# Weighted values on 32-column strips, centred norms, and another split of the turned weights

**Profile.** One profiled execution on the slowest core, in us unless ns is written; L12 is line 12 of the kernel. 1 busy time (PEld: TensorE's weight loads), 2 busy tenths in 40 slices (PEclk: granted clock), 3 DMA queues, 4 the chain that ended last, 5 costly groups with the idle time before them and its releaser, 6 DMA issues.

```text
span 967.5 us, 21927 instructions
## 1 busy us (share of the span) xinstructions
PE 693.3 (72%) x6162; PEld 647.6 (67%) x6162; DVE 647.5 (67%) x1944; ACT 392.0 (41%) x997; POOL 502.6 (52%) x626
## 2 busy tenths in 40 slices
PE   2799999999999999999300000002999999999900
PEld 1689899898989889898200000002999999999900
DVE  5788888888888888887662222225667666666658
ACT  1355555555555555555300000001555555555500
POOL 0555454555455454555127777774555555555510
PEclk9999999999999999999655555555999999999965
DMA  2000111110101166100001111111222222222269
GB/s 64 26 5 27 37 59 36 58 36 34 57 31 30 36 209 142 34 2 2 0 12 54 52 52 52 52 52 47 71 76 77 78 76 76 76 76 76 66 226 309
DMA packets 71586, 62.44 MB, mean 65 GB/s; under 512 B 16514, under 2 KB 65156, under 8 KB 71556
## 3 DMA queue, kind: packets, MB, share of 16 engines
q1 hardware_dynamic: 43680, 30.20, 10.8%
q0 software_dynamic: 8704, 17.91, 5.6%
q10 hardware_dynamic: 19172, 13.98, 4.6%
HBM read 30.46 MB, written 31.60 MB: 64 GB/s over the span
## 4 chain that ended last, share of the span: by engine, by line
PE 71%; issue 10%; POOL 8%; DVE 6%; DMA 2%; DVEq 1%; ACT 1%; POOLq 0%; SPq 0%
PE pair_ps L1132 13%; PE av_ps L1007 12%; POOL routed L476 8%; PE pair_ps L987 5%; PE s_ps L965 4%; PE s_ps L977 4%; PE s_ps L1122 4%; PE s_ps L1121 4%; PE s_ps L1123 4%; PE av_ps L1003 3%; PE misc_ps L1031 2%; PE misc_ps L1038 2%; PE misc_ps L1108 2%; PE misc_ps L1072 2%; PE misc_ps L1074 1%
## 5 line engine op out<-in xcount | busy, mean ns | idle before, releaser
L488 POOL DMA_INDIRECT expert_out<-v_pairs,row_now x144 | 142.2, 987 | 116.6 <-DVE v_pairs L901 93.6
L476 POOL DMA_INDIRECT routed<-v_pairs,slot_now x128 | 126.0, 984 | 68.4 <-issue 36.6
L1108 PE MATMUL misc_ps<-ident,v_pairs 128*128 128x128 f32 x144 | 28.3, 279 | 183.4 <-DMA v_pairs<-routed 182.4
L430 POOL TENSOR_TENSOR rstd<-var_eps,half_power 128x2 f32 (+1 forms) x69 | 48.3, 700 | 201.7 <-DVE var_eps L700 201.7
L613 ACT ACTIVATE v_pairs<-s_ps,v_pairs 128x256 f32<-128x256 f32 x288 | 112.8, 474 | 75.3 <-PE s_ps L1123 75.3
L1108 PEld LDWEIGHTS misc_ps<-ident,v_pairs 128*128 128x128 f32 x144 | 18.3, 144 | 184.7 <-issue 184.7
L1132 PE MATMUL pair_ps<-v_pairs 128*128 128x128 f32 x1152 | 140.1, 275 | 0.0
L1007 PE MATMUL av_ps<-pt,v_pairs 128*128 128x128 f32 x1024 | 135.2, 275 | 0.0
L1132 PEld LDWEIGHTS pair_ps<-v_pairs 128*128 128x128 f32 x1152 | 134.8, 192 | 0.1
L1007 PEld LDWEIGHTS av_ps<-pt,v_pairs 128*128 128x128 f32 x1024 | 124.5, 191 | 0.0
L653 DVE TENSOR_REDUCE mx<-s_ps 128x8 fp32r<-128x616 f32 x128 | 102.2, 798 | 25.3 <-PE s_ps L965 23.3
(11 more groups left out here) (153 smaller groups left out, 1700.4 us busy)
## 6 DMA issues: line engine op xcount, KB each, us to landing
routed<-empty ACTq DMA_DIRECT2D x12, 774.0 KB, 4.6
v_pairs<-routed SPq DMA_DIRECT2D x72, 129.0 KB, 2.1
v_pairs<-expert_out SPq DMA_DIRECT2D x16, 512.0 KB, 5.7
xs<-in_x SPq DMA_DIRECT2D x8, 512.0 KB, 3.8
arena<-in_L_ffn_W SPq DMA_DIRECT2D x2, 2048.0 KB, 10.9
out_x<-xs ACTq DMA_DIRECT2D x16, 256.0 KB, 5.9
expert_out<-v_pairs,row_now POOLq DMA_INDIRECT x144
arena<-in_L_ffn_W SPq DMA_DIRECT2D x4, 512.0 KB, 6.6
```

The source lines that it names most:

```text
L476: nc.gpsimd.indirect_dma_start(out=routed, out_offset=bass.IndirectOffsetOnAxis(ap=slot_now[:, u, c:c + 1], axis=0), in_=nrow[:, u, c, :], ...
L488: nc.gpsimd.indirect_dma_start(out=expert_out, out_offset=bass.IndirectOffsetOnAxis(ap=row_now[:, u, s_:s_ + 1], axis=0), in_=yb[:, u, s_, ...
```

**Starting point.**

| What | Value |
|---|---|
| time, median of 3 | 971.14 us |
| profiled execution | 969.2 us, span 967.5 us, mean granted TensorE clock 0.87 |
| TensorE busy | 693.3 us (72%), 6162 instructions |
| VectorE busy | 647.5 us (67%), 1944 instructions |
| GpSimd busy | 502.6 us (52%) |
| ScalarE busy | 392.0 us (41%) |
| weighted values, L1007 | 1024 passes, 135.2 us, mean 275 ns |
| ScalarE copy of turned weights, L532 | 128 times, 63.3 us, mean 494 ns |
| VectorE shift of the norms, L705 | 69 times, 69.3 us, mean 1004 ns |
| GpSimd power of the variance, L430 | 69 times, 48.3 us, mean 700 ns |

**Computes.**

```python
def layernorm(x, eps=1e-5):
    return (x - mean(x)) / sqrt(var(x) + eps)

def attention(q, k, v):                      # x: (64, 128, 128), ctx: (64, 77, 64)
    qh = heads(q @ Wq + bq)                  # 16 heads of 8
    kh, vh = heads(k @ Wk + bk), heads(v @ Wv + bv)
    attn = softmax(einsum('bhqd,bhkd->bhqk', qh, kh) / sqrt(8))
    return concat(einsum('bhqk,bhkd->bhqd', attn, vh)) @ Wo + bo

def ffn(x):                                  # 8 experts, hidden 512, top 2
    s, i = top_k(softmax(x @ Wg + bg), 2)
    w = s / (sum(s) + 1e-8)
    return sum over e of w[e] * (gelu(x @ W1[e] + b1[e]) @ W2[e] + b2[e])

x = x + tanh(g_xattn) * attention(layernorm(x), ctx, ctx)
x = x + tanh(g_ffn) * ffn(layernorm(x))
```

**Change tried.** The value tiles become 32 columns wide: the eight columns of either head of a chunk, and eight columns of ones for each. Chunk c of a half writes only its own 32 of the 128 output partitions; the chunk of remaining rows still writes all 128, in the same order of columns. The tile of values shrinks from 8192 to 2048 columns of SBUF, so the buffers of the later stages, which lay over it, get a tile of their own. The norms become (x - mean) times power on GpSimd, where they were x times power plus a shift that VectorE made; VectorE now copies mean and variance plus epsilon into a kept tile. ScalarE copies four turned chunks and VectorE the one of the remaining rows, and the zeroing of the second PSUM bank goes away.

```diff
-        v_pairs = sb("v_pairs", [128, 2, CB, HALF, 128])
+        PAIR = 2 * DK        # 16
+        CT = 2 * PAIR        # 32
+        late = sb("late", [128, O_NROW + ROWS_DEEP * 2 * (D + 1)])
+        v_pairs = late[:, 0:2 * CB * HALF * CT].rearrange("p (u b j c) -> p u b j c", u=2, b=CB, j=HALF)
...
 GpSimd, step
-                    nc.gpsimd.tensor_tensor(rstd[:, k + 1, :], var_eps[:, :], half_power[:, :],
+                    nc.gpsimd.tensor_tensor(rstd[:, k + 1, :], mean_var[:, k + 1, :, 1], half_power[:, :],
                                             ALU.pow).then_inc(rstd_done, 1)
...
-                    pool.wait_ge(shift_done, k + 2)
+                    at(pool, xn_done, k + 1)
                     nc.gpsimd.sem_inc(pool_passed)
-                    nc.gpsimd.tensor_tensor(scaled[:, first:last, :], rows,
-                                            rstd[:, k + 1, first:last].unsqueeze(2).broadcast_to([T, last - first, D]),
-                                            ALU.mult).then_inc(scaled_done, 1)
-                    pool.wait_ge(scaled_done, k + 2)
+                    nc.gpsimd.tensor_tensor(centred[:, first:last, :], rows,
+                                            mean_var[:, k + 1, first:last, 0].unsqueeze(2).broadcast_to([T, last - first, D]),
+                                            ALU.subtract).then_inc(centred_done, 1)
+                    pool.wait_ge(rstd_done, k + 2)
+                    pool.wait_ge(centred_done, k + 2)
                     at(pool, turn_ps, k)
                     nc.gpsimd.sem_inc(pool_passed)
-                    nc.gpsimd.tensor_tensor(xn[:, u % 2, first:last, :], scaled[:, first:last, :],
-                                            shift[:, k + 1, first:last].unsqueeze(2).broadcast_to([T, last - first, D]),
-                                            ALU.add).then_inc(xn_done, 1)
+                    nc.gpsimd.tensor_tensor(xn[:, u % 2, first:last, :], centred[:, first:last, :],
+                                            rstd[:, k + 1, first:last].unsqueeze(2).broadcast_to([T, last - first, D]),
+                                            ALU.mult).then_inc(xn_done, 1)
...
 ScalarE, turned
-                    nc.scalar.activation(pt[:, x, 0:3 * T], pair_ps[:, 0, 0:3 * T], ACT.Copy).then_inc(ptA_sb, 1)
+                    nc.scalar.activation(pt[:, x, 0:CH * T], pair_ps[:, 0, :], ACT.Copy).then_inc(ptA_sb, 1)
...
 VectorE
-            nc.vector.memset(pair_ps[:, 1, :], 0.0).then_inc(masks_made, 1)
...
-                    nc.vector.tensor_copy(pt[:, x, 3 * T:5 * T], pair_ps[:, 1, 0:2 * T]).then_inc(ptB_sb, 1)
+                    nc.vector.tensor_copy(pt[0:RR, x, CH * T:(CH + 1) * T], pair_ps[0:RR, 1, 0:T]).then_inc(ptB_sb, 1)
...
-                    nc.vector.tensor_scalar(var_eps[:, :], moments[:, :, 1], EPS, None, ALU.add).then_inc(var_done, 1)
+                    nc.vector.tensor_tensor(mean_var[:, k + 1, :, :], moments[:, :, :],
+                                            zero_eps[:, :].unsqueeze(1).broadcast_to([T, 2, 2]), ALU.add).then_inc(var_done, 1)
...
-                if has_norm(k):
-                    dve.wait_ge(rstd_done, k + 2)
-                    nc.vector.scalar_tensor_tensor(out=shift[:, k + 1, :], in0=moments[:, :, 0], scalar=-1.0,
-                                                   in1=rstd[:, k + 1, :], op0=ALU.mult, op1=ALU.mult).then_inc(shift_done, 1)
...
 TensorE, turn_weights and weighted
-                    for c in range(3):
+                    for c in range(CH):
                         last = nc.tensor.transpose(pair_ps[:, 0, c * T:(c + 1) * T], p[:, x, c * T:(c + 1) * T],
                                                    ident[:, :])
...
-                    nc.tensor.transpose(pair_ps[:, 1, 0:T], p[:, x, 3 * T:4 * T], ident[:, :])
-                    nc.tensor.transpose(pair_ps[0:RR, 1, T:2 * T], p[:, x, 4 * T:4 * T + RR], ident[:, :]).then_inc(ptB_ps, 1)
+                    nc.tensor.transpose(pair_ps[0:RR, 1, 0:T], p[:, x, 4 * T:4 * T + RR], ident[:, :]).then_inc(ptB_ps, 1)
...
-                    nc.tensor.matmul(sums, v_rest[:, buf, j, x, :], pt[0:RR, x, 4 * T:5 * T], start=True, stop=False)
+                    nc.tensor.matmul(av_ps[:, x * T:(x + 1) * T], v_rest[:, buf, j, x, :], pt[0:RR, x, 4 * T:5 * T],
+                                     start=True, stop=False, skip_group_check=True)
                     for c in range(CH):
-
-                        first = x * CH * 128 + c * (128 - 2 * DK)
-                        last = nc.tensor.matmul(sums, pairs[:, first:first + 128], pt[:, x, c * T:(c + 1) * T],
-                                                start=False, stop=(c == CH - 1))
+                        last = nc.tensor.matmul(av_ps[c * CT:(c + 1) * CT, x * T:(x + 1) * T],
+                                                v_pairs[:, buf, j, x * CH + c, :], pt[:, x, c * T:(c + 1) * T],
+                                                start=False, stop=True, skip_group_check=True)
                     last.then_inc(av_done, 1)
```

More of the change, by code:

```diff
@@ L36, in flamingo @@
     RR = HALF * RK
-    HVALS = HALF * DK
     CH = 4
+    PAIR = 2 * DK
+    CT = 2 * PAIR
     SCALE = float(1.0 / (DK ** 0.5))
@@ L75, in flamingo @@
         headmask = sb("headmask", [128, CH])
-        restmask = sb("restmask", [RR, HALF])
+        restmask = sb("restmask", [RR, HALF * DK])
         wq = sb("wq", [D, D])
@@ L102, in flamingo @@
         oT = sb("oT", [128, 2 * T])
-        rden = sb("rden", [T, 2, HALF])
+        rden = sb("rden", [T, HALF, 2])
         cc = sb("cc", [T, 2, D])
@@ L108, in flamingo @@
         moments = sb("moments", [T, 2, 2])
-        var_eps = sb("var_eps", [T, 2])
+        mean_var = sb("mean_var", [T, NORMS, 2, 2])
+        zero_eps = sb("zero_eps", [T, 2])
         half_power = sb("half_power", [T, 2])
         rstd = sb("rstd", [T, NORMS, 2])
-        shift = sb("shift", [T, NORMS, 2])
-        scaled = sb("scaled", [T, 2, D])
+        centred = sb("centred", [T, 2, D])
         xn = sb("xn", [T, 2, 2, D])
@@ L156, in part @@
             return view.rearrange("p (a b c) -> p a b c", b=dims[1], c=dims[2])
-        late = v_pairs[:, :, :, :, :].rearrange("p u b j c -> p (u b j c)")
         O_XG = max(2 * BUNDLE + 2 * FC * TILE, PICKS * RB * 2 * D)
@@ L226, in flamingo @@
         rstd_done = sem("rstd_done")
-        shift_done = sem("shift_done")
-        scaled_done = sem("scaled_done")
+        centred_done = sem("centred_done")
         xn_done = sem("xn_done")
@@ L401, in _ @@
             make(nc.gpsimd.affine_select(out=restmask[:, :], in_=restmask[:, :], compare_op=ALU.is_ge, fill=0.0,
-                                         base=0, pattern=[[-RK, HALF]], channel_multiplier=1))
+                                         base=0, pattern=[[-RK, HALF], [0, DK]], channel_multiplier=1))
             make(nc.gpsimd.affine_select(out=restmask[:, :], in_=restmask[:, :], compare_op=ALU.is_ge, fill=0.0,
-                                         base=RK - 1, pattern=[[RK, HALF]], channel_multiplier=-1))
+                                         base=RK - 1, pattern=[[RK, HALF], [0, DK]], channel_multiplier=-1))
             def routing_consts(k):
@@ L427, in step @@
                     if isinstance(k, int) and k == -1:
-                        pool.wait_ge(masks_made, 2)
+                        pool.wait_ge(masks_made, 4)
                     nc.gpsimd.sem_inc(pool_passed)
-                    nc.gpsimd.tensor_tensor(rstd[:, k + 1, :], var_eps[:, :], half_power[:, :],
+                    nc.gpsimd.tensor_tensor(rstd[:, k + 1, :], mean_var[:, k + 1, :, 1], half_power[:, :],
                                             ALU.pow).then_inc(rstd_done, 1)
@@ L434, in step @@
                     if isinstance(k, int) and k == 0:
-                        pool.wait_ge(masks_made, 10)
+                        pool.wait_ge(masks_made, 11)
                     pool.wait_ge(k_done, turn * 2 + (1 + u // CB))
@@ L547, in step @@
                         if isinstance(c, int) and c == 0:
-                            act.wait_ge(masks_made, 9)
+                            act.wait_ge(masks_made, 10)
                         at(act, av_done, 8 * c - 8)
@@ L628, in _ @@
             nc.vector.memset(ctx_rows[:, :, :, DC:DC + 1], 1.0).then_inc(masks_made, 1)
+            nc.vector.memset(zero_eps[:, 0:1], 0.0).then_inc(masks_made, 1)
+            nc.vector.memset(zero_eps[:, 1:2], EPS).then_inc(masks_made, 1)
             nc.vector.memset(half_power[:, :], -0.5).then_inc(masks_made, 1)
@@ L633, in _ @@
             nc.vector.memset(v_rest[:, :, :, :, :], 0.0).then_inc(masks_made, 1)
-            nc.vector.memset(pair_ps[:, 1, :], 0.0).then_inc(masks_made, 1)
[L635 to L638, removed]
+            dve.wait_ge(masks_made, 7)
+            pairs = v_pairs.rearrange("p u b j c -> p (u b j) c")
+            nc.vector.memset(pairs[0:HI, :, PAIR:PAIR + DK], 1.0).then_inc(masks_made, 1)
```

(47 more changed lines are left out.)

**Effect.** The kernel now needs 3.9% less time.

The changed kernel takes 932.81 us, the median of 4 runs (932.02 to 934.24), against 971.07 us for the kernel before: a ratio of 0.961, 95% interval 0.9591 to 0.9628. That is 38.3 us less. The profiled execution has a span of 930.3 us at a mean granted clock of 0.865.

The account below looks back on a forecast made before the run. TensorE was taken to set the pace in the attention stage. Saving 0.73 us times 64 steps, 47 us, and some 5 us at the start, 971 minus 52 gave 919 us, range 888 to 948 us.

Parts of the forecast that it names:

- TensorE sets the pace, and column strips overlap as the row strips of the scores do: Attention stage: TensorE's instructions run almost without gap, about 7.1 us a step; passes on different column strips overlap like the scores'.
- shorter weight loads: Weighted-value matmuls with 32 output columns: weight loads expected to shorten besides the overlap; no separate size given.
- A group comes to 0.30 us and 0.15 us for leaving the strips, which saves 0.88 us a step: Two groups of four weighted-value matmuls a step, 0.89 us apiece before: each becomes 0.30 us plus 0.15 us a switch.
- The start gives 5 us: Before the first step, TensorE waits for VectorE's zeroing of 8192 columns, 6.88 us; with 2048 columns some 5 us go.
- 0.15 us a step given back, to the queries and logits: Next step's first matmuls wait for ScalarE's queries, then VectorE's logits; 0.15 us of the 0.88 us a step is lost.
- The norms and the split of the copies lie beside the path: The shift leaving VectorE, its smaller copy and the norm's other form were held beside the path; no time counted.

**Why the forecast held in direction and range, and what it mis-sized.**

The main cause is that the four weighted-value matmuls of a half, once each writes its own strip of 32 output columns, overlap on TensorE: eight passes add 0.35 us to the path instead of 0.89 us. With the whole change, but all four chunks on one and the same strip, those passes took 0.99 us and the kernel 995.8 us instead of 932.8 us.

The prediction was 919 us, 52 us less than before; measured were 932.8 us, 38.3 us less, inside its wide range of 888 to 948 us. Its steps:

- **TensorE sets the pace, and column strips overlap as the row strips of the scores do.** Right, as said above. The prediction also counted on shorter weight loads; by themselves these gave nothing, since the passes on one strip kept their old distance.
- **A group comes to 0.30 us and 0.15 us for leaving the strips, which saves 0.88 us a step.** The mechanism was right, the size of the passes too low. The 0.30 us had no row behind it; a group took 0.35 us. The two groups and the instructions behind them took 0.89 + 0.89 + about 0.17 + 0.22 us = 2.17 us before and take 0.35 + 0.36 + 0.26 + 0.42 us = 1.39 us after, which is 0.78 us a step, 50 us in 64 steps. The cost of leaving the strips came out as forecast, 0.29 us more a step for two: the turned norm behind the first group and the query projection behind the second. With the eight chunks of both halves put behind one another the projection was still held up 0.20 us, though ScalarE's copy, the other thing that it needs, had ended 0.9 us earlier; and the turned norm, with no strips ahead of it, took 0.11 us instead of 0.26 us. The Trainium skill, "TensorEngine Tiling (Array Packing)", Key Properties, states that a change of the tiling mode drains TensorE; the 0.20 us agree with it. Entering the strips costs as well, which the sum left out: sixteen passes took 0.57 us and eight 0.35 us, so eight passes alone are 0.22 us and about 0.13 us are left for the entry, an estimate from these two numbers.
- **The start gives 5 us.** It gave 7.0 us: TensorE's first matmul moved from 15.74 to 8.77 us. The shorter zeroing is 5.1 us of it; a second zeroing of 0.48 us and idle time of VectorE between its first instructions are most of the rest. With some 6,400 columns zeroed instead of 2,048 the kernel took 938.1 us, 5.3 us more.
- **0.15 us a step given back, to the queries and logits.** This is the step that failed, in place and in size. 50 us less the 31.3 us that the steps gained leave about 19 us given back, 0.29 us a step. TensorE's waits for the logits did not grow: between 200 and 300 us they are 1.6 us before and after. The wait is another, though in one step the chain over VectorE that ends in it does begin at the queries: VectorE took the first maxima of the scores before it emptied the PSUM bank that TensorE needs next for the turned norms. The former group of 0.89 us had covered this; the group of 0.35 us does not, and TensorE waits 0.28 us a step there. With only that order exchanged the kernel took 917.4 us, 15.4 us less; the same exchange in the kernel before moved it by only 2 us.
- **The norms and the split of the copies lie beside the path.** True before the change: the new norms alone took 973.1 us, against 970.8 us. No longer true once the strips are in: with norms and copies put back together the kernel took 941.6 us, 8.8 us more than the whole change; either of them put back alone cost some 2 us, hardly clear of noise. VectorE's shift of 2 x 128 numbers takes about 1 us in that place, ahead of the queries; how the two parts work together is not shown.

So the 52 us came down to 38.3 us by about 6 us in the passes and 9 us more given back, against 2 us more at the start. That the kernel with the exchanged order came within 2 us of the 919 us forecast is partly luck: its passes saved less and its start more than was forecast.

What stays open: why the new norms alone are 2 us slower, and which waits make up the 3 to 4 us that the version with the exchanged order still lacks against 7.0 + 50 us.

**What to carry to other kernels.**

In this kernel matmuls with few output columns gained from being put on different strips of the array and not from narrow weights alone; each time the strips were left, the next instruction took 0.15 to 0.20 us longer. When the pace-setting engine is made faster, look for what its old time had covered: an engine that serves two of its needs in a fixed order may have to serve them the other way round, and this exchange was worth 15 us on top of the 38 us here. Small work on an engine "off the path" was worth nothing before the change and 8.8 us after it, most of that only with both parts together, so test the parts together.

**What was not expected of the hardware.**

VectorE's `scalar_tensor_tensor` on 2 numbers per row took 0.16 us in the first norm step of the kernel before, where GpSimd did nothing meanwhile:

```profile
26.07 0.16 DVE L705 SCALAR_TENSOR_TENSOR shift<-moments,rstd 128x2 f32<-128x2 f32 x1 [0.93 <-POOL rstd L430]
```

In the steady steps it took 1.04 us, ending together with a GpSimd instruction of 1.2 us that had begun before it. The Trainium skill, "SBUF — State Buffer", 🔬 SBUF: two separate sides, describes a port pair that is locked exclusively between a VectorE instruction with two SBUF inputs and a GpSimd instruction that reads SBUF; these durations agree with it. By contrast VectorE's queries, the same operation with one of two inputs in PSUM, took 0.34 to 0.35 us in the first 14 steps, with GpSimd at work beside them.

Sixteen passes on strips in one run took 0.57 us, eight 0.35 us: the second eight cost 0.22 us, 0.03 us each, a quarter of the 0.11 us that a whole-array pass takes.
